# Attention B of a fused network: queries and keys projected with the weight columns stationary, split, and put in place through HBM

## What was changed

In attention B the projection of queries and keys is turned round: the stationary operand is a chunk of 128 weight columns, and the normed tile streams past it, so the result has features on the partitions, in four chunks of 128 x 128. ScalarE evicts each chunk with its bias as the high part, and VectorE computes the low part from the same chunk. Both are stored into a buffer in HBM (four transfers a tile), and read back from there into the layout that the scores need: four transfers for the keys, eight for the queries. The transposes of the parts, their evictions, the addition of the bias by VectorE and GpSimd's split are gone. The heads' order in the buffers changes (`place`). The tables of the relative bias (`toep`) are loaded by ScalarE's queue instead of SyncE's, first the 512 of 896 columns that the first tile reads, and the other 384 columns at the end of the prologue; the tiles' inputs are loaded ahead of the weights. Some steps of TensorE, ScalarE and VectorE move to other slots of the tile.

```diff
-        qk = sb("qk", [P, 2 * D])
-        parts = sb("parts", [P, 2, HEADS, 4, DH])
-        q_T = sb("q_T", [P, HEADS // 2, SEQ], F32R)
+        hl_T = sb("hl_T", [P, 2, 2, 2, KD, P], F32R)
...
-        PE_QK, PE_OUT, PE_XT, PE_WO, PE_OT, PE_V = 1, 3, 5, 6, 8, 10
-        PE_T = {10: 0, 12: 1, 13: 2, 15: 3}
+        PE_QK, PE_OUT, PE_WO, PE_XT, PE_V, PE_OT = (0, 2), 4, 6, 8, 10, 13
         PE_PV, ACT_O = 11, 12
-        ACT_OUT, ACT_XT = 2, 3
-        ACT_T = {9: 0, 12: 2, 14: 3}
-        DVE_STATS, DVE_QK, DVE_Y, DVE_O, DVE_V, DVE_T1 = 1, 3, 7, 8, 10, 13
+        ACT_HIGH, ACT_OUT, ACT_XT = 1, 3, 6
+        DVE_STATS, DVE_LOW, DVE_Y, DVE_V, DVE_O = 1, 3, 7, 9, 12
...
-        def qk_of(j):
-            return e_T[:, 0, 0, :, :].rearrange("p c t -> p (c t)") if in_prologue(j) and j % 2 else qk[:]
-
...
-        def high_part(j, m):
-            a = parts_of(j)
-            return (a[:, 0, :, 0:2, :], a[:, 1, :, 0:4:2, :])[m].rearrange("p h a x -> p a h x")
-
-        def low_part(j, m):
-            a = parts_of(j)
-            return (a[:, 0, :, 2:4, :], a[:, 1, :, 1:4:2, :])[m].rearrange("p h a x -> p a h x")
+        def chunk(a, n):
+
+            return a[:, n * P:(n + 1) * P]
+
+        def place(h):
+
+            return h // 4 % 2 * 8 + h // 8 * 4 + h % 4
 
...
+        skewed = ext_d[:, P - 1:P - 1 + P * (EXT - 1)].rearrange("h (p w) -> p h w", w=EXT - 1)
...
-            def move_q(j, k):
-
-                wait_apart(sp, t_by_act, 3 * j + 1)
-                wait_apart(sp, t_by_dve, j + 1)
+            def store_parts(j, k):
+
+                wait(sp, hi_ready, j + 1)
+                wait(sp, lo_ready, j + 1)
+                for part in range(2):
+                    for half in range(2):
+                        sp.dma_start(hl_d[k % BODY, half, :, :, :, part, :].rearrange("n i d t -> (i d) n t"),
+                                     hl_T[half * 64:(half + 1) * 64, k % 2, part, :, :, :]
+                                     .rearrange("p m c t -> p (m c) t").bitcast(F32)).then_inc(hl_stored[k % 2], 16)
+
+            def load_k(j, k):
+
+                at = k % IB * P
+                wait_apart(sp, hl_stored[k % 2], 4 * own(j, k))
+                wait_apart(sp, k_moved[k % 2], 4 * own(j, k) - 64)
+                wait_apart(sp, s_done, 16 * (j - k % IB - IB))
+                for half in range(2):
+                    rows = hl_d[k % BODY, half, KD:2 * KD, :, :, :, :].rearrange("c i d b t -> (d b) (c i) t")
+                    for a in range(2):
+                        lo = half * 64 + a * 32
+                        sp.dma_start(k_T[lo:lo + 32, k // IB % 2, :, at:at + P].bitcast(F32), rows)\
+                            .then_inc(k_moved[k % 2], 16)
+
+            def load_q(j, k):
+
                 wait_apart(sp, s_done, 16 * (j - 1))
-                at = k % IB * P
-                for lo in (0, 64):
-                    sp.dma_start(q_apart[lo:lo + 64, k % 2, lo // 64:HEADS:2, :].bitcast(F32),
-                                 q_T[lo:lo + 64, :, at:at + P].bitcast(F32)).then_inc(q_moved[k % 2], 16)
+                for half in range(2):
+                    for a in range(2):
+                        rows = hl_d[k % BODY, half, 0:KD, :, :, a, :].rearrange("c i d t -> d (c i) t")
+                        for b in range(2):
+                            lo = half * 64 + a * 32 + b
+                            sp.dma_start(q_apart[lo:lo + 32 - b:2, k % 2, half * 8:half * 8 + 8, :].bitcast(F32), rows)\
+                                .then_inc(q_moved[k % 2], 16)
...
+            for j in range(3):
+                load_x(j, j)
             sp.dma_start(w_qkv[:], W_qkv.rearrange("(k p) n -> p k n", p=P)).then_inc(w_loaded, 16)
-            sp.dma_start(b_qkv[:], b_qkv_d.partition_broadcast(P)).then_inc(w_loaded, 16)
+            sp.dma_start(b_cols[:], b_qkv_d[0:2 * D].rearrange("(n p) -> p n", p=P),
+                         allow_slow_non_contiguous=True).then_inc(w_loaded, 16)
+            sp.dma_start(b_v[:], b_qkv_d[2 * D:3 * D].partition_broadcast(P)).then_inc(w_loaded, 16)
+            for j in range(3, 7):
+                load_x(j, j)
+            for j in range(AHEAD):
+                store_parts(j, j)
+                load_k(j, j)
+                if j == 0:
+                    sp.wait_ge(q_cleared, 1)
+                    load_q(0, 0)
             sp.dma_start(w_o[:], W_out.rearrange("(k p) n -> p k n", p=P)).then_inc(w_loaded, 16)
             sp.dma_start(b_o[:], b_out.partition_broadcast(P)).then_inc(w_loaded, 16)
-            for j in range(3):
-                load_x(j, j)
-
-            skewed = ext_d[:, P - 1:P - 1 + P * (EXT - 1)].rearrange("h (p w) -> p h w", w=EXT - 1)
-            for h in range(0, HEADS, 2):
-                sp.dma_start(toep[:, h:h + 2, :], skewed[:, h:h + 2, 0:TOEP]).then_inc(toep_loaded[h // 4], 16)
-                if h // 2 < 4:
-                    load_x(3 + h // 2, 3 + h // 2)
-
-            sp.wait_ge(q_cleared, 1)
-            move_q(0, 0)
 
             def step(i, k):
-                if not isinstance(i, int) or i + 1 < N:
-                    move_q(i + 1, k + 1)
+                load_q(i + 1, k + 1)
                 load_x(i + AHEAD + 3, k + AHEAD + 3)
+                store_parts(i + AHEAD, k + AHEAD)
+                load_k(i + AHEAD, k + AHEAD)
...
-            def split(j):
-
-                wait(pool, qk_ready, j + 1)
-                wait_apart(pool, t_ps, 4 * (j - 1) if in_prologue(j) else 4 * j)
-                for m in range(2):
-                    nc.gpsimd.tensor_scalar(high_part(j, m).bitcast(F32R), unsplit(j, m), 1.0, None, ALU.mult)\
-                        .then_inc(hi_ready, 1)
-                if not in_prologue(j):
-                    for m in range(2):
-                        wait(pool, hi_ready, 2 * j + 1 + m)
-                        nc.gpsimd.tensor_tensor(low_part(j, m).bitcast(F32R), unsplit(j, m), high_part(j, m),
-                                                ALU.subtract).then_inc(parts_ready, 1)
-
...
-            pool.wait_ge(w_loaded, 4 * 16)
-            normalise(0, 0)
-            for j in range(AHEAD):
-                normalise(j + 1, j + 1)
-                split(j)
-            normalise(AHEAD + 1, AHEAD + 1)
+            for j in range(AHEAD + 2):
+                normalise(j, j)
+            pool.wait_ge(w_loaded, 5 * 16)
 
             def step(i, k):
-                split(i + AHEAD)
...
-            def copy_t(j, k, n):
-                wait(act, t_ps, 4 * j + n + 1)
-
-                wait(act, s_done, t_out_free(j, k, n))
-                nc.scalar.activation(t_out(n, k), psum_heads(M[T_BANK[n]][:]), ACT.Copy).then_inc(t_by_act, 1)
+            def high(j, k):
+
+                wait(act, qk_ps, j + 1)
+                wait(act, hl_stored[k % 2], 4 * own(j, k) - 64)
+                for n in range(2 * KD):
+                    last = nc.scalar.activation(hl_T[:, k % 2, 0, n // KD, n % KD, :], chunk(QK(j), n), ACT.Identity,
+                                                bias=b_cols[:, n:n + 1])
+                last.then_inc(hi_ready, 1)
...
+            for h in range(0, HEADS, 2):
+                act.dma_start(toep[:, h:h + 2, SEQ - P:TOEP], skewed[:, h:h + 2, SEQ - P:TOEP])\
+                    .then_inc(toep_loaded[h // 4], 16)
+            act.wait_ge(b_scaled, 1)
             copy_xn_T(0, 0)
             for j in range(AHEAD):
                 if j + 1 < AHEAD:
                     copy_xn_T(j + 1, j + 1)
-                for n in (0, 2, 3):
-                    copy_t(j, j, n)
+                high(j, j)
             copy_xn_T(AHEAD, AHEAD)
+            for h in range(0, HEADS, 2):
+                act.dma_start(toep[:, h:h + 2, 0:SEQ - P], skewed[:, h:h + 2, 0:SEQ - P]).then_inc(toep_rest, 16)
...
-                    if s in ACT_T:
-                        copy_t(i + AHEAD, k + AHEAD, ACT_T[s])
+                    if s == ACT_HIGH:
+                        high(i + AHEAD, k + AHEAD)
...
-            def add_qk(j):
-                wait(dve, qk_ps, j + 1)
-                wait(dve, parts_ready, 2 * (j - 1) if in_prologue(j) else 2 * j)
-                nc.vector.tensor_tensor(qk_of(j), QK(j), b_qkv[:, 0:2 * D], ALU.add).then_inc(qk_ready, 1)
+            def low(j, k):
+                wait(dve, hi_ready, j + 1)
+                wait(dve, hl_stored[k % 2], 4 * own(j, k) - 64)
+                for n in range(2 * KD):
+                    last = nc.vector.scalar_tensor_tensor(hl_T[:, k % 2, 1, n // KD, n % KD, :], chunk(QK(j), n),
+                                                          b_cols[:, n:n + 1],
+                                                          hl_T[:, k % 2, 0, n // KD, n % KD, :].bitcast(F32),
+                                                          ALU.add, ALU.subtract)
+                last.then_inc(lo_ready, 1)
...
-            def copy_t(j, k, n):
-                wait(dve, t_ps, 4 * j + n + 1)
-                wait(dve, s_done, t_out_free(j, k, n))
```

(183 more changed lines are left out.)

9 lines of the change are left out of this document (1 added, 8 removed).

## The program it belongs to

```python
qkv = x @ W_qkv + b_qkv
qkv = qkv.reshape(B, S, 3, NHEAD, D_K)
q, k, v = (qkv[:, :, 0], qkv[:, :, 1], qkv[:, :, 2])
scores = jnp.einsum('bihd,bjhd->bhij', q, k) / jnp.sqrt(jnp.float32(D_K))
rel = jnp.clip(idxs[:, None] - idxs[None, :] + MAX_REL, 0, 2 * MAX_REL)
scores = scores + jnp.transpose(rel_bias[rel], (2, 0, 1))[None]
attn = jax.nn.softmax(scores, axis=-1)
out = jnp.einsum('bhij,bjhd->bihd', attn, v).reshape(B, S, D)
return out @ W_out + b_out
```

## Baseline

| what | before |
| --- | --- |
| median of 3 runs | 2528.95 us (2528.6 to 2532.16) |
| profiled execution, its own time | 2529.91 us |
| its span | 2528.2 us |
| TensorE, VectorE, ScalarE, GpSimd busy in the span | 91%, 63%, 53%, 45% |
| mean granted TensorE clock | 0.946 |
| transfers of the queries, 66 of 256 KB | 3.8 us from issue to landing (median) |
| start of one tile's transfers and of the next one's | 1501.01 and 1522.97 us |

### Profiler output for the unedited kernel

The page is one execution under the profiler, slowest core; times in us unless marked ns, Lnnn a source line. Parts: engine busy times, 40 slices in busy tenths (PEclk is TensorE's granted clock), DMA queues, the critical chain, the costliest instruction groups (busy, mean ns, idle before and its releaser), DMA issues. The chain is left out here.

```text
span 2528.2 us, 61457 instructions
## 1 busy us (share of the span) xinstructions
PE 2300.5 (91%) x16896; PEld 1787.0 (71%) x16897; DVE 1596.4 (63%) x3935; ACT 1341.2 (53%) x2931; POOL 1129.6 (45%) x1249
## 2 busy tenths in 40 slices
PE   6999999969987999994999998999997998799998
PEld 3444444438876888882777777777776887688887
DVE  5888888854533454443888887887885453344444
ACT  4888888854222322221777776777774322222232
POOL 4777777753372333335333332333333246233333
PEclk9999999975998999997999999999997699899999
DMA  4777777752346544335111111111112235554432
GB/s 128 205 207 208 207 208 203 204 173 99 97 158 192 152 102 103 56 48 179 34 39 44 46 46 42 42 39 42 46 46 91 75 124 190 157 136 104 102 54 44
DMA packets 258846, 282.76 MB, mean 112 GB/s; under 512 B 27090, under 2 KB 224210, under 8 KB 254546
## 3 DMA queue, kind: packets, MB, share of 16 engines
q1 hardware_dynamic: 211922, 226.25, 29.9%
q0 software_dynamic: 26880, 35.93, 8.2%
q10 hardware_dynamic: 19872, 18.38, 2.8%
HBM read 135.74 MB, written 110.39 MB: 97 GB/s over the span
## 5 line engine op out<-in xcount | busy, mean ns | idle before, releaser
L1132 DVE CUSTOM_DVE_ANT_0 ab_e_t<-ab_s,ab_toep 128x512 f32<-128x512 f32 x512 | 347.3, 689 | 130.2 <-PE ab_s L1286 129.4
L1865 ACT ACTIVATE f_gate<-f_bank 128x512 f32<-128x512 f32 x208 | 124.4, 598 | 492.3 <-PE f_bank L2220 353.6
L401 ACT ACTIVATE aa_e_t<-aa_s,aa_neg_max 128x512 f32<-128x512 f32 x512 | 350.5, 707 | 53.0 <-DVE aa_neg_max L470 52.2
L1042 ACT ACTIVATE ab_e_t<-ab_e_t,ab_neg_max 128x512 f32<-128x512 f32 x512 | 363.4, 721 | 23.1 <-DVE ab_neg_max L1132 23.1
L470 DVE TENSOR_REDUCE aa_neg_max<-aa_s 128x1 f32<-128x512 f32 x512 | 334.9, 684 | 36.4 <-PE aa_s L573 32.2
L1294 PE MATMUL ab_et<-ab_ident_r,ab_e_t 128*128 128x128 f32 x2048 | 319.0, 279 | 22.4 <-DVE ab_e_T L1142 19.1
L2220 PE MATMUL f_bank<-f_ring,f_x_T_high 128*128 x1152 | 334.0, 412 | 2.1 <-ACT f_x_T_high L1875 2.1
L968 POOL TENSOR_SCALAR ab_parts<-ab_qk 128x512 fp32r<-128x512 f32 x68 | 100.6, 1496 | 446.9 <-DVE ab_qk L1110 446.9
L1294 PEld LDWEIGHTS ab_et<-ab_ident_r,ab_e_t 128*128 128x128 f32 x2048 | 231.2, 141 | 92.6 <-issue 41.1
L2114 DVE TENSOR_TENSOR f_hid_T_low<-f_bank,f_hid_T_high 128x512 fp32r<-128x512 f32 x144 | 99.6, 692 | 302.1 <-ACT f_hid_T_high L1881 302.1
L1286 PE MATMUL ab_s<-ab_k_T,ab_q_apart 128*128 128x512 f32 x512 | 248.1, 486 | 15.6 <-issue 8.6
(11 more groups left out here) (225 smaller groups left out, 4726.2 us busy)
## 6 DMA issues: line engine op xcount, KB each, us to landing
f_ring<-experts_up SPq DMA_DIRECT2D x16, 2048.0 KB, 8.9
f_x_t<-slot_rows ACTq DMA_DIRECT2D x138, 130.0 KB, 2.3
aa_k_T<-aa_qk_T SPq DMA_DIRECT2D x132, 128.0 KB, 2.4
ab_q_apart<-ab_q_T SPq DMA_DIRECT2D x66, 256.0 KB, 3.8
slot_rows<-aa_blank SPq DMA_DIRECT2D x64, 260.0 KB, 2.8
experts_up<-aa_w_split SPq DMA_DIRECT2D x32, 512.0 KB, 3.4
f_ring<-experts_down SPq DMA_DIRECT2D x16, 1024.0 KB, 11.3
aa_w_raw<-in_L_ffn_We SPq DMA_DIRECT2D x33, 256.0 KB, 2.7
```

The lines of the kernel that those rows point to most:

```text
L401: nc.scalar.activation(e_t[:, g, e, :], S[e][:], ACT.Exp, bias=shift, scale=-1.0, accum_out=den[:, g, e:e + 1]).then_inc(exp_done, 1)
L1042: nc.scalar.activation(e_t[:, q, :], e_t[:, q, :], ACT.Exp, bias=neg_max[:, q:q + 1], scale=-1.0)\
L1132: nc.vector.tensor_tensor_reduce(out=e_t[:, s % 8, :], in0=S[(k * 16 + s) % 3][:], in1=toep[:, s, at:at + SEQ], scale=1.0, scalar=3.0e38, ...
```

## Expected

The prediction took TensorE to bound attention B's 32 tiles. It summed 35 us from TensorE's saving, 4 us from shorter waits and 4 us before the first scores to 43 us, giving 2486 us, range 2458 to 2514.

## Timing with the edit

The kernel now needs 2.1% more time.

The changed kernel takes 2583.74 us (median of 4 runs, 2576.82 to 2584.16), the kernel before 2529.44 us beside it. The ratio is 1.0206 with a 95% interval of 1.0193 to 1.0219: 54 us slower, where 43 us faster were forecast.

The account below looks back on a forecast made before the run.

Parts of the forecast that it names:

- TensorE is the limit of the tile: In attention B's 32 tiles, TensorE, busy 189.81 of 200 us, was taken to set the pace of about 22 us a tile.
- The size of TensorE's saving: In each attention B tile, removed transposes less a slower projection save TensorE about 1.1 us, 35 us over 32 tiles.
- The projection with four times the weight loads: In each tile, projecting queries and keys 128 columns at a time holds TensorE 1.9 to 2.1 us, for 1.71 before.
- the transposes: In each tile, the four groups of four transposes of the parts that leave TensorE hold it 1.2 to 1.5 us.
- The shrinking waits: In attention B's tiles, some short waits of TensorE for VectorE and ScalarE shrink, gaining 4 us more.
- The prologue: Before attention B's first scores, tables off the queries' queue, set against four tiles' store, wait and load, gain 4 us.
- a wait of 6.92 us: Before the first scores, TensorE waited 6.92 us for queries whose transfers stood in one queue behind the bias tables.
- four laps of 7.6 us: In the prologue, four tiles each pass through store, wait and load in order, about 7.6 us each.
- The strongest way to the other side: Sixteen small-piece transfers a tile in one queue outlast the tile: 24 us a tile, about 2590 us; slower given 0.08.

## Looking back

### Why the prediction was wrong

The prediction was 2486 us (2458 to 2514) and faster with a chance of 0.87; the change made the kernel 54 us slower, 2583.74 for 2529.44 us.

**The main cause.** The change moved work off TensorE in a stage whose pace was set by the order of work between TensorE and VectorE, so the saving bought nothing; and its own order of work was worse in two places. In the tiles, VectorE and ScalarE were made to stand in their queues before results that TensorE had yet to make: a tile went from 21.94 to 22.95 us, and with four of these places put right and nothing else it took 22.12 us and the kernel 2557.41 us. The prologue, from the stage's first transfer to the first scores, became 29 us longer; with the second part of the bias tables loaded later, the weights first, and the inputs no longer all ahead of the first store, 18.7 of these 29 us came back. With both kinds of edit the kernel took 2539.39 us, so 44 of the 54 us were order and placing alone.

**The step that failed: TensorE is the limit of the tile.** It was read from a busy share of 95% (189.81 of 200 us). With 12 of the 16 transposes that the change removes taken out of the kernel before, TensorE's busy time fell by 0.86 us a tile and the tile by only 0.45 us; the kernel gained 7 us where a TensorE limit gives 27 to 36. What set the pace is a loop over two slots: scores, VectorE's addition of the bias, VectorE's eviction of the transposed exponentials behind it, the next transposes, the next scores. With the eviction put ahead of the addition, and no work added or removed, the tile of the changed kernel, with its order otherwise put right as above, fell from 22.12 to 19.98 us and the kernel to 2475.69 us, 0.9789 (0.9773 to 0.9805) of the kernel before. The same swap on the kernel before took its tile from 21.94 to 21.38 us and the kernel to 2509.51 us. So TensorE was near its limit before the change, 0.56 us a tile away, but what the change then took off it went into waiting. Only with the swap is TensorE the limit: it is busy in all of 119.86 us (changed kernel) and in 127.20 of 128.30 us (kernel before).

The Trainium skill, page "Perfetto Trace Analysis", section "Identifying the Most-Contended Engine", calls the busy share of matmuls a poor measure of how close a kernel is to its roofline (the best that its work allows), because pipelined instructions look smaller in the trace. This case's traces agree that the share misleads, though here it looked too large: TensorE was 97% busy in six tiles (127.86 of 131.66 us) of a kernel whose tile a mere swap on VectorE shortened by 0.56 us. The Trainium skill, page "TensorE: Matmul & The Clock Gate", in its table of specifications, has the queues of VectorE and ScalarE as strict first in, first out. The traces agree for VectorE: an eviction that could have run in VectorE's wait for the scores ran behind the addition, and reordering it in the program was worth 2.1 us a tile in the changed kernel with its order otherwise put right.

**The size of TensorE's saving** was forecast at 1.1 us a tile. It is there, and somewhat larger: with the swapped order on both, the kernel before has a tile of 21.38 us and the changed one 19.98, 1.40 us apart. The projection with four times the weight loads cost 1.78 us for 1.71, less than the 1.9 to 2.1 us that were allowed for; the transposes cost 1.5 us, the top of the 1.2 to 1.5 us that were forecast, though one group of the four took 0.57 us in the kernel before, and not 0.4 at most. So the arithmetic on TensorE was fair, and its way to the end was wrong.

**The shrinking waits** (4 us forecast) went the other way: TensorE's idle time rose from 0.6 to 2.2 us a tile. The prediction added up the work of VectorE and ScalarE, and expected a little less of it. (It counted three evictions that go; there are four, three of ScalarE's and one of VectorE's.) The measured work is nearly the same, 18.4 and 18.3 us a tile for VectorE and 17.2 for ScalarE in both. What the prediction did not look at is when each result is made and when it is taken.

**The prologue** (4 us of gain forecast, 29 us of loss measured) failed in two of its terms, and the gain itself follows from none of them: a wait of 6.92 us that might go stood against four laps of 7.6 us, about 30 us, that came. (The wait was read rightly, but it began at 1192.26, behind the next input's transposes, not at 1191.6.) The tables were thought to be out of the way on another queue; their second part held up the third tile's store, from whose start 13.5 us passed to its key load instead of 4.5, and with that part moved later the prologue was 8.5 us shorter. The Trainium skill, page "Trainium Kernel Development and Optimization", section "Key Constraints", says that transfers from SyncE's, ScalarE's and GpSimd's queues run on the same 16 engines and interleave, so that a second queue saves issue time only; the trace agrees with its 13.5 us, while tables of ScalarE's queue and a store of SyncE's were in flight together. And the four laps could not begin at once: the weights came behind the inputs (2.9 us less with the weights first), and the first store stood 7.1 us behind four inputs' loads although its parts were ready. The laps themselves, with all this put right, took 35.3 us from the first store to the first scores, for the 30 us that were named.

**The strongest way to the other side**, sixteen transfers a tile in one queue that outlast the tile, gave nearly the measured time (2590 us) by coincidence and is not what happened: behind the first scores TensorE never waits for the queries' or keys' transfers, and the kernel with its places put right carries the same transfers at 91 GB/s in a tile of 22.12 us, the one with the swapped order at 101 GB/s in 19.98 us.

**What stays open.** About 10 us of the prologue remain over the kernel before. The trace shows four tiles going through store, wait and load in one queue; no run took that apart. Nor did a run take apart the four places in the tile, or give the share of the inputs' order in the prologue, which is 7.3 us by difference only.

### What to carry to other kernels

An engine that is busy 95% of the time need not be the limit: look for a loop in which two engines wait for each other in turn, and before work is taken off the busy one, try the order of the other's queue. Here that gave 19 us on the kernel before, and 64 us once work had been taken off TensorE, without a change of work. When a schedule is written in slots, check for each result when it is made and when it is taken, and confirm it in the list of waits: four places altered by one slot were worth 0.83 us a tile here. And bulk loads on another queue are not out of the way of small transfers that the next step waits for: here 13.5 us passed where 4.5 would do.

### What the runs showed of the hardware that was not expected

- Sixteen multiplications of 128 columns, each with a weight load, held TensorE 1.78 us (two halves, each 0.88 to 0.90 us in the six tiles in which TensorE was never idle), where four of 512 columns with four loads held it 1.71 us: twelve more weight loads were all but free at a granted clock of 1.00.
- In the prologue 4.5 to 5.8 us passed from the first issue of a tile's store to the load behind it, but 13.5 to 13.8 us (in three traces) while 3.1 MB of tables from another queue were in flight, and 8.2 to 8.7 us (in three others) in the first tile, behind the same tables in the same queue.
- Splitting the queries' transfer of a tile from two issues into eight with the same bytes raised the time in which the queue issues them from 1.3 us (once 1.8) to between 5.1 and 5.9 us in six tiles.
